# Two output biases: from TensorE products to GpSimd additions, in a graph network kernel

**Trace summary.** The page is one execution under the profiler, slowest core; times in us unless marked ns, Lnnn a source line. Parts: engine busy times, 40 slices in busy tenths (PEclk is TensorE's granted clock), DMA queues, the critical chain, the costliest instruction groups (busy, mean ns, idle before and its releaser), DMA issues.

```text
span 2438.1 us, 38139 instructions
## 1 busy us (share of the span) xinstructions
PE 2337.7 (96%) x11383; PEld 1468.8 (60%) x11383; DVE 1951.4 (80%) x7317; ACT 1616.5 (66%) x3092; POOL 1389.1 (57%) x1380
## 2 busy tenths in 40 slices
PE   3899999999999999999999999999996999999997
PEld 2566666666666666666666666666663555555554
DVE  6888888889889889889888888888865577667663
ACT  3778778877877877877877787777862333434332
POOL 5555555554554554544544545545425787888886
PEclk8999999999999999999999999999998999999999
DMA  5555655665665664655555555555334444444442
GB/s 151 133 150 151 157 154 146 161 157 141 163 164 130 166 167 124 172 161 128 167 160 135 160 161 143 156 157 150 112 116 125 143 129 137 136 132 139 128 135 64
DMA packets 185563, 351.10 MB, mean 144 GB/s; under 512 B 37834, under 2 KB 90968, under 8 KB 185359
## 3 DMA queue, kind: packets, MB, share of 16 engines
q1 hardware_dynamic: 131150, 245.61, 31.6%
q0 software_dynamic: 51744, 101.48, 20.1%
q10 hardware_dynamic: 2464, 1.58, 0.2%
HBM read 220.85 MB, written 129.25 MB: 144 GB/s over the span
## 4 chain that ended last, share of the span: by engine, by line
PE 85%; POOL 7%; issue 3%; DVE 2%; ACT 1%; DMA 1%; POOLq 0%; SPq 0%; ACTq 0%; DVEq 0%
PE psD L357 25%; PE psV L332 16%; PE psU L332 16%; PE psT L327 8%; PE psD L350 5%; PE psD L332 4%; POOL out L935 3%; POOL room L931 3%; PE psU L327 2%; PE psV L357 2%; PE psV L453 2%; PE psU L345 2%; PE psV L454 2%; POOL room L1006 1%; PE psV L452 1%
## 5 line engine op out<-in xcount | busy, mean ns | idle before, releaser
L537 ACT ACTIVATE room<-room,an_shift,an_rstd 128x128 f32<-128x128 f32 x1568 | 622.7, 483 | 11.3 <-DVE an_shift L696 11.3
L677 DVE BATCH_NORM_STATS2 an_stats<-room 128x6 f32<-128x128 f32 x2352 | 481.6, 277 | 8.9 <-DMA room<-x 5.6
L941 POOL DMA_DIRECT2D room<-x x98 | 94.7, 966 | 550.3 <-DVE room L712 550.3
L357 PE MATMUL psD<-W2bs,room 128*128 128x128 f32 x3136 | 402.1, 281 | 0.0
L357 PEld LDWEIGHTS psD<-W2bs,room 128*128 128x128 f32 x3136 | 364.8, 191 | 44.4 <-issue 44.4
L327 PEld LDWEIGHTS psT<-ident,room 128*128 128x128 f32 x1960 | 226.9, 142 | 182.1 <-issue 140.6
L327 PE MATMUL psT<-ident,room 128*128 128x128 f32 x1960 | 259.7, 276 | 47.2 <-ACT room L537 27.4
L527 ACT ACTIVATE room<-psT 128x1024 f32<-128x1024 f32 (+1 forms) x294 | 251.1, 872 | 11.7 <-PE psT L327 11.7
L935 POOL DMA_INDIRECT out<-room,rowidx x196 | 205.8, 1050 | 58.0 <-issue 52.3
L931 POOL DMA_INDIRECT room<-x_scratch,src_row x196 | 197.5, 1008 | 70.5 <-issue 67.8
L357 PE MATMUL psD<-upd_W2s,room 128*128 128x128 f32 x1568 | 228.8, 289 | 0.0
(11 more groups left out here) (118 smaller groups left out, 3837.2 us busy)
## 6 DMA issues: line engine op xcount, KB each, us to landing
room<-x SPq DMA_DIRECT2D x98, 512.0 KB
room<-x POOLq DMA_DIRECT2D x98, 512.0 KB, 5.6
x_scratch<-room SPq DMA_DIRECT2D x98, 512.0 KB, 4.8
out<-room SPq DMA_DIRECT2D x98, 512.0 KB
a_room<-edge_attr_T SPq DMA_DIRECT2D x49, 256.0 KB, 3.2
a_same<-same_scratch SPq DMA_DIRECT2D x49, 256.0 KB, 3.4
x_scratch<-a_room SPq DMA_DIRECT2D x49, 256.0 KB, 7.8
room<-x_scratch SPq DMA_DIRECT2D x49, 256.0 KB, 3.9
```

The lines of the kernel that those rows point to most:

```text
L357: last = pe.matmul(tile(ps, j), tile(part, j), weights[:, h, :], start=False, stop=(h == len(parts) - 1 and j == first + TILES - 1))
L537: last = act.activation(tile(dst, j), tile(src, j), func, bias=an.shift[r][:, c:c + 1], scale=an.rstd[r][:, c:c + 1])
L677: last = dve.bn_stats(norms.stats[b % 2][:, first + j, :], tile(src, j))
L941: pool.dma_start(dst, src, accum_op=ALU.add).then_inc(semaphore, 16)
```

**Old kernel.**

| what | value |
| --- | --- |
| median of 3 runs | 2438.29 us (2436.95 to 2438.69) |
| the profiled execution's own time | 2440.02 us |
| span of the profile | 2438.1 us |
| granted TensorE clock, mean | 0.989 |
| TensorE busy | 2337.7 us, 96% |
| VectorE busy | 1951.4 us, 80% |
| ScalarE busy | 1616.5 us, 66% |
| GpSimd busy | 1389.1 us, 57% |
| chain that ended last | PE 85%, POOL 7%, issue 3%, DVE 2% |

**Computes.**

```python
h = relu(layernorm(x))
# layer 0
m   = relu(concat(h[src], h[dst], edge_attr) @ msg_W1 + msg_b1) @ msg_W2 + msg_b2
agg = segment_sum(m, dst)
upd = relu(concat(h, agg) @ upd_W1 + upd_b1) @ upd_W2 + upd_b2      # upd_b2
x   = x + layernorm(h + upd) * gamma + beta
h = relu(layernorm(x))
# layer 1
m   = relu(concat(h[src], edge_attr) @ W1a + b1a) @ W1b + b1b
agg = segment_mean(m, dst)
x   = x + relu(concat(h, agg, u) @ W2a + b2a) @ W2b + b2b           # b2b
```

**Change tried.** The bias products on TensorE, their rows and the splitting of them on VectorE are gone. GpSimd adds `upd_b2` to n_xn and a_xdn, in place, once they have been transposed, and `b2b` to n_x1 once it was normalized and stored; VectorE's sums wait for these additions. In GpSimd's step the additions stand ahead of the DMAs, behind the waits for the affine. VectorE's affine of the edges moves ahead of the output sum; the gathers and the edge addition of GpSimd move by a step.

```diff
 # loading
-        free_b = sb("free_b", [P, 3, P])
-        gamma_b, beta_b, b2b_b = (free_b[:, k, :] for k in range(3))
+        free_b = sb("free_b", [P, 4, P])
+        gamma_b, beta_b, b2b_b, upd_b2_b = (free_b[:, k, :] for k in range(4))
...
 # TensorE
-                    biased_rows_product(psV, UPD_B2, [a_uT], upd_W2s, 0).then_inc(A["o_ps"], 1)
+                    rows_product(psV, [a_uT], upd_W2s, 0, TILES).then_inc(A["o_ps"], 1)
...
-                        biased_rows_product(psD, B2B, [n_v0T[p % 2], n_v1T[p % 2]], W2bs, TILES * half_).then_inc(N["o_ps"], 1)
+                        rows_product(psD, [n_v0T[p % 2], n_v1T[p % 2]], W2bs, TILES * half_, TILES).then_inc(N["o_ps"], 1)
...
-                    for half_ in range(2):
-                        last = biased_rows_product(psD, UPD_B2, [n_uT[p % 2]], upd_W2s, TILES * half_)
-                    last.then_inc(N["d_ps"], 1)
+                    rows_product(psD, [n_uT[p % 2]], upd_W2s, 0, PAIR_TILES).then_inc(N["d_ps"], 1)
...
 # VectorE, at the start of a step
                     affine(p, T, PAIR_TILES, n_t[p % 2], n_x1[p % 4], N["z"], 2 * (p + 1), N["zb"])
+                e = k - 2
+                if even and edge(e):
+                    dve.wait_ge(S["norms"], 2 * e + 3 + 3)
+                    if edge(e - 2):
+                        dve.wait_ge(a_stored[e % 2], landed(e - 2, 2))
+                    affine(2 * e + 3, ET, TILES, a_t, a_new[e % 2], A["z"], e + 1, A["zb"])
                 p = s - 4
...
+                    dve.wait_ge(N["x1b"], p + 1)
                     for half_ in range(2):
                         dve.wait_ge(N["o_ps"], 2 * p + half_ + 1)
...
-                e = k - 2
-                if even and edge(e):
-                    dve.wait_ge(S["norms"], 2 * e + 3 + 3)
-                    if edge(e - 2):
-                        dve.wait_ge(a_stored[e % 2], landed(e - 2, 2))
-                    affine(2 * e + 3, ET, TILES, a_t, a_new[e % 2], A["z"], e + 1, A["zb"])
...
                     dve.wait_ge(N["d_ps"], p + 1)
+                    dve.wait_ge(N["hb"], p + 1)
                     dve.tensor_tensor(n_t[p % 2][:, :], n_xn[p % 2][:, :], psD[:, :], ALU.add).then_inc(N["t"], 1)
...
                     dve.wait_ge(A["o_ps"], e + 1)
+                    dve.wait_ge(A["hb"], e + 1)
                     dve.tensor_tensor(a_t[:, :], a_xdn[e % 2][:, :], psV_lo, ALU.add).then_inc(A["t"], 1)
...
 # GpSimd
+            def add_row(t, row, n):
+                return pool.tensor_tensor(tiles(t), tiles(t), row.unsqueeze(1).broadcast_to([P, n, P]), ALU.add)
...
-                p = s - 1
-                if pair(p):
-                    pool.wait_ge(N["zb"], p + 1)
-                    add_in(n_x1[p % 4][:, :], node_rows(x, p), n_x1_in[p % 4])
+                if pair(s - 1):
+                    pool.wait_ge(N["zb"], s - 1 + 1)
+                if even and edge(k - 2):
+                    pool.wait_ge(A["zb"], k - 2 + 1)
+                p = s
+                if pair(p):
+                    if p == 0:
+                        pool.wait_ge(free_in, 16)
+                    pool.wait_ge(N["hT_ps"], p + 1)
+                    add_row(n_xn[p % 2], upd_b2_b, PAIR_TILES).then_inc(N["hb"], 1)
+                p = s - 3
+                if pair(p):
+                    pool.wait_ge(N["x1n"], p + 1)
+                    pool.wait_ge(n_x1_stored[p % 4], landed(p, 4))
+                    add_row(n_x1[p % 4], b2b_b, PAIR_TILES).then_inc(N["x1b"], 1)
+                e = k
+                if not even and edge(e):
+                    pool.wait_ge(A["sd_ps"], e + 1)
+                    add_row(a_xdn[e % 2], upd_b2_b, TILES).then_inc(A["hb"], 1)
                 e = k - 2
-                if even and edge(e):
+                if not even and edge(e):
                     pool.wait_ge(A["zb"], e + 1)
                     pool.tensor_tensor(a_new[e % 2][:, :], a_new[e % 2][:, :], a_xd[e % 4][:, :], ALU.add
                                        ).then_inc(A["new"], 1)
+                p = s - 1
+                if pair(p):
+                    add_in(n_x1[p % 4][:, :], node_rows(x, p), n_x1_in[p % 4])
                 e = k + 2
-                if even and edge(e):
+                if not even and edge(e):
...
                         gather(tile(a_xd[e % 4], j), x, dstc[:, e, j:j + 1], a_xd_in[e % 4])
-                if not even and edge(e):
+                e = k + 1
+                if even and edge(e):
...
                         gather(tile(a_xs[e % 2], j), x, srcc[:, e, j:j + 1], a_xs_in[e % 2])
```

More of the change, by code:

```diff
@@ L75, in build @@
         b2a_full = sb("b2a_full", [P, 2])
[L77 to L81, removed]
         msg_W2T = sb("msg_W2T", [P, P])
@@ L166, in build @@
         W = sems("folded", "pe dve rows_in")
-        bias_in, bias_chain, bias_rows_in = map(sem, ("bias_in", "bias_chain", "bias_rows_in"))
         S = sems("batch", "stats link var sd norms")
-        N = sems("n", "xn hT_ps hT u_ps uT d_ps t z zb x1n h1T_ps h1T v0_ps v1_ps v0T v1T o_ps out")
+        N = sems("n", "xn hb x1b hT_ps hT u_ps uT d_ps t z zb x1n h1T_ps h1T v0_ps v1_ps v0T v1T o_ps out")
         n_x_in, n_x1_in, n_x1_stored = (slot_sems(f"n_{w}", 4) for w in ("x_in", "x1_in", "x1_stored"))
         n_out_stored = slot_sems("n_out_stored", 2)
-        A = sems("a", "xsn xdn sd_ps sdT m_ps mT sum u_ps uT o_ps t z zb new")
+        A = sems("a", "hb xsn xdn sd_ps sdT m_ps mT sum u_ps uT o_ps t z zb new")
         a_xs_in, a_attr_in, a_stored = (slot_sems(f"a_{w}", 2) for w in ("xs_in", "attr_in", "stored"))
@@ L179, in build @@
         b_attr_in, b_same_in = slot_sems("b_attr_in", 2), slot_sems("b_same_in", 2)
-        FIRST, END = -4, max(NP + 5, 2 * EG + 4)
+        FIRST, END = -4, max(NP + 5, 2 * EG + 5)
         LAST_BATCH = max(NP + 1, 2 * EG + 1)
@@ L230, in _ @@
             load_x(0)
-            sp.dma_start(bias_rest[:, 0, :, :], free_rows[2:4, :].rearrange("(o k) f -> o k f", o=1)).then_inc(bias_in, 16)
             sp.dma_start(nextc[:, :, :], next_cols).then_inc(next_in, 16)
@@ L253, in _ @@
                     sp.wait_ge(L["counts_out"], 32)
[L254 to L257, removed]
                 if s == 2:
@@ L292, in _ @@
                     sp.dma_start(node_rows(out, p), n_out[p % 2][:, :]).then_inc(n_out_stored[p % 2], 16)
-                e = k - 2
-                if s % 2 == 1 and edge(e):
+                e = k - 3
+                if s % 2 == 0 and edge(e):
                     sp.wait_ge(A["new"], e + 1)
@@ L347, in rows_product @@
                 return last
[L349 to L359, removed]
             def fold_first():
@@ L460, in _ @@
                         pe.wait_ge(N["out"], p - 4 + 1)
-                    if p == 0:
-                        pe.wait_ge(bias_rows_in, 48)
-                    for half_ in range(2):
-                        last = biased_rows_product(psD, UPD_B2, [n_uT[p % 2]], upd_W2s, TILES * half_)
-                    last.then_inc(N["d_ps"], 1)
+                    rows_product(psD, [n_uT[p % 2]], upd_W2s, 0, PAIR_TILES).then_inc(N["d_ps"], 1)
                 if s == -1:
@@ L550, in _ @@
             weights(W2bs, W2b, last_w_in)
-            act.dma_start(free_b[:, :, :], free_rows[0:3, :].rearrange("(o k) f -> o k f", o=1).broadcast_to([P, 3, P])
+            act.dma_start(free_b[:, :, :], free_rows.rearrange("(o k) f -> o k f", o=1).broadcast_to([P, 4, P])
                           ).then_inc(free_in, 16)
@@ L765, in lists_third @@
                 dve.reciprocal(rcount, count3).then_inc(L["rcount"], 1)
[L767 to L779, removed]
             for r in range(2):
@@ L783, in _ @@
             dve.memset(one[:, :], 1.0)
-            dve.memset(ones3[:, :], 1.0)
             dve.memset(eps[:, :], LN_EPS).then_inc(const_ready, 1)
@@ L842, in _ @@
                     dve.wait_ge(A["o_ps"], e + 1)
+                    dve.wait_ge(A["hb"], e + 1)
                     dve.tensor_tensor(a_t[:, :], a_xdn[e % 2][:, :], psV_lo, ALU.add).then_inc(A["t"], 1)
                 if s == -2:
-                    bias_split()
                     lists_first()
```

**Outcome.** The kernel now needs 3.7% more time.

The changed kernel takes 2530.03 us (median of 4, 2524.49 to 2533.07) against 2438.49 us before: 1.037 times as long, 95% interval 1.0346 to 1.0395. The profiled execution has a span of 2522.7 us against 2438.1.

What follows compares the result with a forecast made beforehand. TensorE was taken as the limit until about 1,840 us, then GpSimd, about 0.5 us under 35.86 per double step: 24 us less over some 47, a few more from the last steps, less stalls. Forecast 2415 us, 2385 to 2460.

Steps and rivals of the forecast that it cites:

- nine bias products per two steps: First part, TensorE: removing them at 0.32 us each cuts two steps from 35.86 us by 2.9 to about 33.0.
- GpSimd would be the limit with next to no wait left: First part: the additions fill GpSimd's 12.5 us of waits for VectorE per two steps, making it the limit.
- The price of the additions: GpSimd, two steps: four additions of 1,024 columns at 2.5 us and one of 512 at 1.3, 11.4 us.
- GpSimd's own sum for two steps: First part: GpSimd's work with the additions takes 34.6 to 35.8 us, about 0.5 us under today's 35.86.
- Small stalls between the now equally full engines: First part: VectorE waits for the addition ahead of its own sum, taking back some gain; no size given.
- The way to the other side: GpSimd and VectorE stall each other 1.5 us per double step: 36.8 us, kernel about 2475; slower overall had 0.26.
- The last steps: End of the first part, without gathers for edges: they run at TensorE's new pace, giving back a few us more.

**Why the prediction was wrong.**

The forecast was 2415 us, faster; measured are 2530.03, 3.7% slower than the 2438.49 before. The main cause: GpSimd became the limit, with no wait left, and in that state its DMA issues run beside VectorE's affine of the layer norm. The second half of that affine (the multiplication by rstd and the addition of beta) held one of them in nearly every step, for 1.8 to 3.7 us in place of 0.94. With only this operation replaced by one that reads one SBUF tensor in place of two (beta left out, its length the same), the changed kernel took 2365.79 us, and the DMAs that started beside it 1.09 us at most: the holding costs 164 us, and without it the kernel is 3% faster than before.

Point by point:

- That TensorE was the limit before, and that its nine bias products per two steps were worth 140 us if nothing else was in the way: right. The kernel before without these products (both biases left out) took 2294.09 us, 144 us less by the medians, and a period of 33.31 us for two steps where 33.0 were forecast.
- That GpSimd would be the limit with next to no wait left: right. With the bias products put back beside the additions the kernel took 2526.18 us, the same as without them within the runs' spread.
- The price of the additions, 11.4 us in two steps: right but for its size. They take 2.364 us for 1,024 columns against 2.5, 10.7 us in all.
- GpSimd's own sum for two steps, 34.6 to 35.8 us against 35.86 of the kernel before (36.28 on average over 35 double steps): this is the step that failed. It took the DMA issues over at the 0.94 to 0.99 us that they had in the kernel before. That length was measured where GpSimd, by its wait for the affine, never met it. Measured are 38.45 us: 4.2 us are the excess of held DMAs, and the rest, about 34.2 us, lies just under the forecast, as the additions were cheaper. With the row-map DMAs moved ahead of the gathers of x, the gathers were the ones held (1.692 and 1.321 us on average, the row map's back at 0.949 and 1.008) and the time was 2541.01 us, so the holding follows the place in the step and not which indirect DMA stands there.
- "Small stalls between the now equally full engines", from VectorE's waits for the additions, were to take back some of the gain: a second miss, since the reordering of VectorE had no price in the sum. The change moved VectorE's affine of the edges ahead of its sum from psD, and TensorE waits for that sum before it writes psD again. With additions of 8 columns the changed kernel took 2369.55 us (one run); with VectorE's old order as well, 2292.84. So 77 us are in this move alone. It doesn't show in the 2530 us, where GpSimd is slower still. The kernel without the holding, at 2366 us, stands at two limits that nearly coincide: this one, with a period of 34.98 us, and GpSimd's own time, 34.92 us with no wait in it. So taking away one of them alone can't be expected to bring 2293.
- The way to the other side that was named, 2475 us: too near, and by another mechanism. It let the two engines wait for each other at the additions. VectorE does wait there, but as the follower of a GpSimd that itself waits for nobody. In the waits of the changed kernel in 300 to 1650 us (total, times, longest; L788 is VectorE's sum from psD, L904 GpSimd's addition):

```profile
DVE room L788 <- POOL room L904: 178.7, 67, 3.3
```

- The last steps: they do give something back. The DMA that adds x is issued for the last time at 1900.19 us against 1806.0, 94 us later; the span is only 85 us longer. 5.7 us of the difference lie ahead of the first gather of the second part; how they arise isn't shown.

The terms together, by medians: products off, with GpSimd's new order and additions of 8 columns, 2438 to 2293 us (-146); VectorE's new order, to 2370 (+77); full additions with the holding that comes with them, to 2530 (+160).

The Trainium skill, "SBUF — State Buffer", section "SBUF: two separate sides", says that VectorE and GpSimd share one pair of SBUF ports under an exclusive lock. A VectorE operation in a two-port mode takes it, and one with two SBUF inputs takes it only against a GpSimd operation that reads SBUF; its warning that GpSimd can't write the descriptors of its DMAs meanwhile stands with the two-port mode. The trace has GpSimd's indirect DMAs held beside operations with two SBUF inputs as well, the affine's second half (3.62 us) and a scan (1.97 us), while beside the one-input operation they took 0.98 us. This fits two inputs as a condition. It isn't enough: the affine's first half, which writes in place, reads two SBUF tensors too, and of 106 DMAs that started beside it in the changed kernel none took over 1.19 us. Why it lets them through wasn't tried and stays open, and that the shared ports are the reason is argued and not shown.

How the whole would have come out with full additions, VectorE's old order and no holding wasn't tried either. By the run without the holding, GpSimd's 34.9 us for two steps would be its limit, an estimate.

**What to carry to other kernels.**

An engine that waits may be waiting out a conflict: before filling its idle time, look at what runs on its neighbour in exactly that time, and take the lengths of its operations as valid only for where they stand now. Before moving work to GpSimd, list the operations on VectorE that read two SBUF tensors and see whether its DMA issues would come to run beside them: the affine's second half and the scan held them here, the affine's first half didn't. A held issue costs only where the engine has no idle time left: with additions of 8 columns and VectorE's old order, DMAs were held too, and the kernel took 2292.84 us. And where a change also reorders an engine's step, price the reorder by itself: here a block of 2.3 us ahead of a sum that frees PSUM cost 77 us, more than half of what the change was to bring.

**What the runs showed of the hardware.**

- An indirect DMA issued by GpSimd that starts beside the affine's second half takes 1.8 to 3.7 us in place of 0.94 (68 of 78 in 300 to 1650 us). It is let go near the end of the whole run of VectorE operations, and not after one. In odd steps, where the run ends with the eight of the second half, the held DMA ends 0.8 to 0.9 us behind them; in even steps, where four of the edges' first half follow without a gap, it ends 1.9 us behind the eight. So the first half keeps a DMA that is held already, though one that starts beside it goes through.
- The affine's second half as a TENSOR_SCALAR, with a column in place of the second tensor, takes as long (2.14 against 2.18 us for eight) and holds nothing (0.98 us).
- The other way round, a small VectorE operation on two SBUF tensors (L655 after, L683 before) went from 235 to 628 ns on average in 300 to 1650 us. In every other step it takes about 1.03 us, beside GpSimd's addition of two SBUF tensors (L937), which started 0.3 us ahead; the one at 1009.99 us ends within 0.1 us of it:

```profile
L683 DVE TENSOR_TENSOR an_diff<-an_stats 128x36 f32<-128x36 f32 x74 | 17.4, 235 | 2.5
```

```profile
L655 DVE TENSOR_TENSOR an_diff<-an_stats 128x36 f32<-128x36 f32 x70 | 44.0, 628 | 2.4
```

```profile
1009.69 1.25 POOL L937 TENSOR_TENSOR a_room<-a_room 128x512 f32<-128x512 f32 x1
```

```profile
1009.99 1.03 DVE L655 TENSOR_TENSOR an_diff<-an_stats 128x36 f32<-128x36 f32 x1
```
